# Last block of a four-block attention kernel: seven products of quarters for eight in the up-projection, softmax divided by GpSimd ahead of the transposes, new orders of work in all blocks

### What does this kernel compute?

```python
# L3, per sequence: D = 512, H = 16 heads of HD = 32, INNER = 2048
h  = layer_norm(x, ln1_w, ln1_b)
q, k, v = h @ q_w + q_b, ctx @ k_w + k_b, ctx @ v_w + v_b     # heads of 32
s  = einsum('bqhd,bkhd->bhqk', q, k) / sqrt(HD)               # masked over keys
o  = einsum('bhqk,bkhd->bqhd', softmax(s, axis=-1), v)
x  = x + o @ cproj_w + cproj_b
h2 = layer_norm(x, ln2_w, ln2_b)
out = x + gelu_tanh(h2 @ fc_w + fc_b) @ proj_w + proj_b        # 512 -> 2048 -> 512
```

### Which lines change?

In phase c the 16 `F` steps of a turn become 8 pairs `F0..F7`, `f0..f7`. A pair computes a product of 256 features by 512 tokens over 512 inputs as 2x2 quarters (128 features by 256 inputs, and 256 inputs by 256 tokens), by seven products of quarters in place of eight (Winograd's form). Its first four products are issued in `F`, its last three in `f`. GpSimd forms the sums of weight quarters (once at the start for one of them, in `g` and `G` for the others), VectorE the four sums of activation quarters (`T0`) and the sums of products (`F`, `f`). ScalarE's GELU is three instructions a pair.

The softmax takes its exponential on ScalarE right behind the maximum, eight instructions a unit with the row sum accumulated, VectorE inverts eight sums a row, and GpSimd multiplies ahead of the transposes; the products with ones are gone. The whitened rows use other tiles, and some steps are cut in four. The tables of all three phases have a new order.

```diff
@@ -151,11 +151,10 @@
     SLOTS = [
-        [("sc0", 0), ("ta3", -1), ("cT", 1), ("tb3", -1), ("k", 1), ("fs1", -2), ("pv3", -1), ("th0", -1), ("xT", 1), ("fTa1", -2), ("fTb1", -2),
-         ("xb1", -1)],
-        [("sc1", 0), ("o1", -1), ("ta0", 0), ("y1", -2), ("tb0", 0), ("f0", -1), ("v", 1), ("n1", -1), ("pv0", 0), ("fr0", -1), ("wy1", -2)],
-        [("sc2", 0), ("ta1", 0), ("tb1", 0), ("q0", 1), ("fs0", -1), ("pv1", 0), ("th1", -1), ("fTa0", -1), ("fTb0", -1), ("xb0", 0)],
-        [("sc3", 0), ("o0", 0), ("ta2", 0), ("y0", -1), ("tb2", 0), ("f1", -1), ("q1", 1), ("n0", 0), ("pv2", 0), ("fr1", -1), ("wy0", -1)],
+        [("sc0", 0), ("ta3", -1), ("cT", 1), ("tb3", -1), ("k", 1), ("xT", 1), ("fs1", -2), ("pv3", -1), ("th0", -1), ("fTa1", -2), ("xb1", -1), ("fTb1", -2)],
+        [("sc1", 0), ("o1", -1), ("y1", -2), ("ta0", 0), ("tb0", 0), ("f0", -1), ("pv0", 0), ("n1", -1), ("fr0", -1), ("v", 1), ("ta1", 0), ("wy1", -2)],
+        [("sc2", 0), ("tb1", 0), ("q0", 1), ("fs0", -1), ("pv1", 0), ("th1", -1), ("fTa0", -1), ("fTb0", -1)],
+        [("xb0", 0), ("o0", 0), ("ta2", 0), ("sc3", 0), ("y0", -1), ("tb2", 0), ("f1", -1), ("q1", 1), ("pv2", 0), ("n0", 0), ("fr1", -1), ("wy0", -1)],
     ]
     OFF = {s: off for slot in SLOTS for s, off in slot}
...
@@ -746,22 +745,22 @@
     LAG = {"p": 1, "l": 0, "f": -1, "e": -2}
     SLOTS_OF = [
-        [("e", "fv0"), ("p", "x2"), ("l", "v0x")],
-        [("e", "fv1"), ("p", "stats")],
-        [("l", "u"), ("l", "v0y"), ("l", "ut")],
-        [("p", "whiten"), ("f", "gn_mean"), ("p", "n1"), ("l", "v1"), ("l", "g0x"), ("f", "gn_var"), ("p", "shift")],
-        [("f", "gn_div"), ("l", "g0y"), ("l", "g1x"), ("l", "g1y"), ("f", "gate")],
-        [("p", "h"), ("l", "own0"), ("p", "a0")],
+        [("p", "x2"), ("e", "fv0"), ("l", "v0x")],
+        [("e", "fv1")],
+        [("l", "u"), ("p", "stats"), ("l", "v0y"), ("l", "ut")],
+        [("l", "g0x"), ("f", "gn_mean"), ("p", "whiten"), ("l", "v1"), ("f", "gn_var"), ("p", "n1")],
+        [("f", "gn_div"), ("p", "shift"), ("l", "g0y"), ("l", "g1x"), ("l", "g1y"), ("l", "own0"), ("f", "gate")],
+        [("p", "h"), ("p", "a0")],
         [],
         [("p", "a1")],
         [("f", "o0"), ("f", "o1")],
-        [("p", "td"), ("p", "sum3"), ("p", "k0x"), ("f", "stats")],
-        [("p", "sum2"), ("p", "w"), ("p", "k0y"), ("p", "k1x")],
-        [("f", "whiten"), ("p", "k1y"), ("f", "n2")],
-        [("p", "m4"), ("p", "r0"), ("l", "own1")],
-        [("f", "shift"), ("p", "r1"), ("p", "first")],
-        [("p", "uk"), ("f", "fk0")],
-        [("f", "fk1"), ("f", "fr0"), ("f", "fr1")],
+        [("p", "td"), ("p", "k0x"), ("f", "stats")],
+        [("f", "whiten"), ("p", "w"), ("p", "k0y"), ("p", "sum3")],
+        [("f", "n2"), ("p", "sum2"), ("p", "k1x"), ("p", "k1y"), ("f", "shift")],
+        [("p", "m4"), ("p", "r0")],
+        [("f", "fk0"), ("p", "r1"), ("p", "first"), ("l", "own1")],
+        [("f", "fr0"), ("p", "uk")],
+        [("f", "fk1"), ("f", "fr1")],
     ]
...
-    TABLE = """F0 hb w1 F1 F2 F3 n1 R0 q0 R1 q1 s0 R2 s1 R3 F4 t0 s2 F5 t1 p0 s3 F6 F7 t2 p1
-               q2 R4 s4 R5 t3 p2 s5 q3 R6 R7 t4 p3 s6 F8 F9 t5 p4 s7 F10 F11 t6 p5 R8 R9 t7 p6 R10 p7 R11
-               F12 o0 F13 o1 F14 o2 F15 o3 R12 w2 R13 n2 R14 R15""".split()
-    LAG = {s: 0 if s[0] in "FRh" else 1 for s in TABLE}
+    TABLE = """h0 F0 f0 h1 g2 h2 F1 G1 f1 G2 F2 h3 a0 f2 g3 G3 a1 R0 F3 R1 a2 a3 f3 w1 R2 n1 m0 g4 R3 G4 g5 F4
+               q0 f4 s0 e0 q1 s1 g6 R4 t0 s2 G5 e1 F5 p0 f5 e2 R5 t1 s3 R6 G6 p1 g7 t2 e3 q2 p2 R7 t3 s4 F6 p3
+               q3 e4 f6 s5 F7 G7 t4 f7 s6 e5 p4 R8 t5 e6 s7 R9 p5 R10 t6 e7 g0 R11 p6 t7 R12 p7 o0 g1 o1 o2 o3 w2
+               G0 R13 n2 T0 R14 R15""".split()
+    LAG = {s: 0 if s[0] in "FfRhgG" else 1 for s in TABLE}
+    LAG.update({s: 1 for s in ("g0", "g1", "G0")})
     ITEMS = {}
...
+            return tuple(fc_w[:, 2 * k:2 * k + 2, n * P:n * P + P] for k in range(2))
+        def part_of(u):
+            return fcT[u // 2 % 2][:, 2 * (u % 2):2 * (u % 2) + 2, :].rearrange("p m n -> p (m n)")
...
                     bank = fill(j, s, needs=[("t%d" % n, 1)])
-                    pe.wait_ge(ones_set.sem, 1)
                     if n == 0:
                         pe.wait_ge(*v_loaded(j, 16))
-                    for den in range(2):
-                        for b in range(2):
-                            for r in range(P // HD):
-                                head = c * P + r * HD
-                                w = ones[:, :] if den else v_tm[:, 2 * pair_ + b, head:head + HD]
-                                at = (2 * den + b) * T
-                                mm = nc.tensor.matmul(bank[HD * r:HD * r + HD, at:at + T], w, probsT[n % 2][:, 2 * r + b, :], start=True, stop=True)
+                    for b in range(2):
...
-                    linear(j, s, fc_w, n, xT2, "n2")
+                    fc_products(j, s, n)
+                elif s[0] == "f":
+                    fc_sums(j, n)
                 elif s[0] == "R":
                     part, g = divmod(n, G)
-                    bank = fill(j, s, needs=[("F%d" % (KC * part + KC - 1),)])
+                    bank = fill(j, s)
+                    pe.wait_ge(*gelu_done(j, 4 * part + 4))
                     for m in range(KC):
                         mm = nc.tensor.matmul(bank, fcT[part % 2][:, m, g * T:g * T + T], proj_w[:, KC * part + m, :], start=(m == 0), stop=(m == KC - 1))
                     mm.then_inc(*ring.filled.up())
-            run(pe, step, skipped(pe, None))
+            def product(bank, at, w, src, start=False, stop=False):
+                for k in range(2):
+                    mm = nc.tensor.matmul(bank[:, at * HALF:at * HALF + HALF], w[:, k, :], src[:, k, :], start=start and k == 0, stop=stop and k == 1,
+                                          skip_group_check=True)
+                return mm
+            def fc_products(j, s, u):
+                first, second = fill(j, s, 0), fill(j, s, 1)
+                left, (s1, s3) = fc_halves(2 * u)[0], (fc_s[u % 2][:, k, :, :] for k in range(2))
+                pe.wait_ge(fc_s2.sem, NF)
+                pe.wait_ge(*ln_t_step(j, 4))
+                product(first, 0, left, xT2[:, 0:2, 0:HALF], start=True)
+                product(first, 1, fc_halves(2 * u + 1)[0], ln_t[:, 1, :, :], stop=True).then_inc(*ring.filled.up())
+                pe.wait_ge(*fc_s_ready(j, 2 * u + 2))
+                product(second, 0, s1, ln_t[:, 0, :, :], start=True)
+                product(second, 1, s3, xT2[:, 0:2, HALF:], stop=True).then_inc(*ring.filled.up())
+            def fc_sums(j, u):
+                s = "F%d" % u
+                first, second = (pR[:, ring.bank(s, b), :] for b in range(2))
+                pe.wait_ge(*fc_s4_ready(j, u + 1))
+                pe.wait_ge(*fc_step(j, 3 * u + 1))
+                product(second, 0, fc_s4, xT2[:, 2:4, HALF:])
+                product(second, 1, fc_halves(2 * u + 1)[1], ln_t[:, 2, :, :], stop=True)
+                pe.wait_ge(*fc_step(j, 3 * u + 3))
+                product(first, 0, fc_halves(2 * u)[1], xT2[:, 2:4, 0:HALF], stop=True).then_inc(*fc_done.up())
+            run(pe, step, skipped(pe))
...
-                        drain(j, probsT[n % 2][:, 4 * b:4 * b + 4, :].rearrange("p h t -> p (h t)"), s, b, func=ACT.Exp)
-                elif s[0] == "F":
-                    part = n // KC
-                    if part >= 2:
-                        act.wait_ge(*full(j, "R%d" % (G * (part - 1) - 1)))
-                    elif (j + -1).exists():
-                        act.wait_ge(*full(j + -1, "R%d" % (G * (part + 3) - 1)))
-                    drain(j, fcT[part % 2][:, n % KC, :], s, func=ACT.Gelu_apprx_tanh, bias=col("L3_xattn_fc_b", n))
-
-            run(act, step, skipped(act, "act"))
+                        drain(j, probsT[n % 2][:, 4 * b:4 * b + 4, :].rearrange("p h t -> p (h t)"), s, b, func=ACT.Copy)
+                elif s[0] == "s":
+                    act.wait_ge(*max_found(j, n + 1))
+                    for u in range(UH):
+                        ins = nc.scalar.activation(S[n % 2][:, u, :], S[n % 2][:, u, :], ACT.Exp, bias=negmax[n % 2][:, u:u + 1], accum_out=esum[n % 2][:, u:u + 1])
+                    ins.then_inc(*summed.up())
+                elif s[0] == "f":
+                    part = part_of(n)
+                    bank = pR[:, ring.bank("F%d" % n, 0), :]
+                    def gelu(src, lo, hi, chunk):
+                        return nc.scalar.activation(part[:, lo * HALF:hi * HALF], src, ACT.Gelu_apprx_tanh, bias=col("L3_xattn_fc_b", 2 * n + chunk))
+                    act.wait_ge(*out(j, "F%d" % n, 1))
+                    gelu(bank[:, 0:HALF], 0, 1, 0).then_inc(*emptied["fc_sum"].up())
+                    gelu(part[:, HALF:2 * HALF], 1, 2, 0).then_inc(*gelu_done.up())
+                    gelu(part[:, 2 * HALF:], 2, 4, 1).then_inc(*gelu_done.up())
...
```

(157 more changed lines are left out.)

39 lines of the change are left out of this document (21 added, 18 removed).

### What did one profiled run look like?

The page is one execution under the profiler, slowest core; times in us unless marked ns, Lnnn a source line. Parts: engine busy times, 40 slices in busy tenths (PEclk is TensorE's granted clock), DMA queues, the critical chain, the costliest instruction groups (busy, mean ns, idle before and its releaser), DMA issues. The chain is left out here.

```text
span 4165.8 us, 75480 instructions
## 1 busy us (share of the span) xinstructions
PE 3964.3 (95%) x30176; PEld 2490.4 (60%) x30176; DVE 2253.5 (54%) x2705; ACT 1493.8 (36%) x2616; POOL 1407.9 (34%) x1178
## 2 busy tenths in 40 slices
PE   6999999996999999999999999978999999999998
PEld 5666666763666666666666666644544545545543
DVE  3666666663367777767777774325443443434420
ACT  2555555554144344444444433212222322212220
POOL 2333334331255555555555553102121121211210
PEclk8999999998999999999999999989999999999999
DMA  3221222212320010000110002132011010110100
GB/s 103 77 85 64 81 72 80 73 55 80 135 80 31 31 42 31 31 31 33 41 38 31 31 31 90 66 125 91 1 42 42 1 41 7 36 42 1 42 11 10
DMA packets 123614, 211.78 MB, mean 51 GB/s; under 512 B 19296, under 2 KB 39776, under 8 KB 121760
## 3 DMA queue, kind: packets, MB, share of 16 engines
q1 hardware_dynamic: 120736, 200.80, 14.1%
q10 hardware_dynamic: 2560, 6.29, 0.4%
HBM read 125.24 MB, written 67.11 MB: 46 GB/s over the span
## 5 line engine op out<-in xcount | busy, mean ns | idle before, releaser
L2103 PE MATMUL c_pR<-c_proj_w,c_fcT 128*128 128x512 f32 x1024 | 460.2, 598 | 7.2 <-PEq L1953 3.2
L2043 PE MATMUL c_pR<-s_Wfr,c_fc_w 128*128 128x512 f32 x1024 | 456.1, 596 | 4.9 <-ACTq L1953 1.9
L1651 DVE COPY_PREDICATED b_A<-b_mask,b_pS 128x2048 f32<-128x2048 uint32 x96 | 304.4, 3171 | 184.4 <-PE b_pS L1306 183.4
L708 POOL TENSOR_TENSOR a_S<-a_S,a_negmax 128x2048 f32<-128x2048 f32 x64 | 231.0, 3609 | 475.5 <-DVE a_negmax L642 475.5
L1804 POOL TENSOR_TENSOR b_R<-b_R,b_Wh 128x512 f32<-128x512 f32 x192 | 219.1, 1141 | 503.5 <-PE b_pS L1306 503.5
L2043 PEld LDWEIGHTS c_pR<-s_Wfr,c_fc_w 128*128 128x128 f32 x1024 | 192.0, 190 | 241.5 <-issue 238.1
L2103 PEld LDWEIGHTS c_pR<-c_proj_w,c_fcT 128*128 128x128 f32 x1024 | 189.5, 190 | 234.9 <-issue 223.7
L2214 DVE TENSOR_TENSOR c_res<-c_res,c_pR 128x512 f32<-128x512 f32 x128 | 88.0, 687 | 407.4 <-PE c_pR L2103 382.6
L2240 POOL TENSOR_TENSOR c_S<-c_S,c_negmax 128x1024 f32<-128x1024 f32 x64 | 121.3, 1896 | 528.5 <-DVE c_negmax L2186 528.5
L1306 PE MATMUL b_pS<-b_R,b_kT 32*128 32x128 f32 x6144 | 227.4, 284 | 41.9 <-POOL b_kT L1809 27.6
L1306 PEld LDWEIGHTS b_pS<-b_R,b_kT 32*128 32x128 f32 x6144 | 190.5, 187 | 126.7 <-issue 76.5
(11 more groups left out here) (262 smaller groups left out, 7879.2 us busy)
## 6 DMA issues: line engine op xcount, KB each, us to landing
a_c<-ctx SPq DMA_DIRECT2D x16, 512.0 KB, 3.6
a_x<-x SPq DMA_DIRECT2D x16, 512.0 KB, 4.6
a_kexp<-a_kT SPq DMA_DIRECT2D x512, 16.0 KB, 1.8
mid_cT<-a_cT SPq DMA_DIRECT2D x16, 512.0 KB, 3.0
a_xl<-x SPq DMA_DIRECT2D x32, 256.0 KB, 3.1
a_cl<-ctx SPq DMA_DIRECT2D x32, 256.0 KB, 3.7
mid_x<-a_xl SPq DMA_DIRECT2D x32, 256.0 KB, 2.5
mid_wy<-a_wy SPq DMA_DIRECT2D x32, 256.0 KB, 2.1
```

What stands on the lines that cost most here:

```text
L708: nc.gpsimd.tensor_tensor(S[n % 2][:, :, :], S[n % 2][:, :, :], negmax[n % 2][:, :].unsqueeze(2).to_broadcast([P, RH, T]), ALU.add)\
L1651: nc.vector.copy_predicated(A[:, :, :].rearrange("p q (n two h) -> p q n two h", two=2, h=h)[:, :, :, 1, :], masks[h][:, :].bitcast(U32).r ...
L2043: mm = nc.tensor.matmul(bank, w[:, c, at * P:at * P + P], src[:, c, :], start=(c == 0), stop=(c == KC - 1))
L2103: mm = nc.tensor.matmul(bank, fcT[part % 2][:, m, g * T:g * T + T], proj_w[:, KC * part + m, :], start=(m == 0), stop=(m == KC - 1))
```

### How fast was the old version?

| | us |
|---|---|
| median of 3 runs | 4158.98 |
| lowest and highest | 4158.3, 4162.31 |
| the profiled execution | 4167.61 |
| its span | 4165.8 |
| TensorE busy in the span | 3964.3 (95%) |
| VectorE busy | 2253.5 (54%) |
| ScalarE busy | 1493.8 (36%) |
| GpSimd busy | 1407.9 (34%) |

### Faster or slower?

Change in run time: +0.76%.

The changed kernel takes 4195.72 us (median of 4 runs, 4192.8 to 4197.52) against 4160.65 us for the kernel before (median of 4, 4158.3 to 4168.31): ratio 1.0076, 95% interval 1.0063 to 1.0089. By the medians it is 35 us slower, by the interval 26 to 37 us, where 43 us faster was forecast. In the two profiled executions the spans are 4165.8 and 4192.3 us, 26.5 us apart.

The account below looks back on a forecast made before the run. TensorE was taken to bound phase c. Work shed, waits, edges and new orders summed as -86 + 35 + 20 - 12 = -43 us, giving 4116 us, between 4065 and 4165; faster 0.76, same 0.09, slower 0.15.

Parts of the forecast that it names:

- the work taken off TensorE: Phase c: seven products of quarters and no products with ones shed 46 and 40 us of TensorE work, together 86 us.
- waits: Phase c's full turns: TensorE waits 7 us a turn, some 50 us over seven at worst; 35 counted, its queue hiding part.
- the edges: First turn's attention and last turn's MLP have no partner, and the scores-to-transposes chain is eight exponentials longer: 20 us more.
- the orders: Phases a and b: the new orders may win back part of idle time like 44 us in 500; 12 us counted.
- the up-projection: Phase c: 1024 matmul records, 457 us, become 1792 narrower ones, 411 us, by seven products of quarters: 46 us less.
- the products with ones: Phase c: their 1024 records at 0.039 us each go away, 40 us less for TensorE.
- the sums ahead of the first three second halves of a pair: Phase c, f0 to f2: each follows straight on its F and waits about 1 us for a sum over 512 PSUM values.
- one bank freed late: Phase c, F7: needs a bank that f6 frees only after two sums and a GELU, about 2 us.
- the last norm: Phase c, ahead of n2: four o steps in a row outrun VectorE, about 2 us.
- The slower case that I named: Phase c's 64 units: late transposes and f steps behind VectorE's masks, 1 us each: 4244 us at worst, half 4180; slower 0.15.

### Why was the prediction wrong?

**The main cause: one job put ahead of another on GpSimd.** The changed kernel is 35 us slower than the kernel before because GpSimd, ahead of all its steps of the last phase, waits for the MLP weights and forms sixteen sums of weight quarters. The first norm of the phase needs GpSimd's standard deviation, so TensorE stands for 48.3 us from the phase's first instruction to its first matmul, against 8.0 before. In the trace GpSimd starts the sums at 2804.84 us, 29.7 us after the phase began, works on them for 12 us, and only then serves the norm at 2816.80:

```profile
2804.84 0.72 POOL L2351 TENSOR_TENSOR c_fc_w<-c_fc_w 128x256 f32<-128x256 f32 x1 [68.98 <-DMA c_proj_w<-L_xattn_proj_w]
```

With these sums and their wait alone moved behind the units of the first attention, the kernel took 4155.31 us, 40.4 less, and was 0.2% faster than the kernel before (ratio 0.998, interval 0.9971 to 0.999). This is the step of the prediction that failed: it had no term for GpSimd's work at the start of the phase, which put it at nothing, and it cost 40 us. The diff showed the loop and its wait; I looked for waits in the turns and did not ask what stands first in each engine's program.

**The whole sum.** The forecast was -86 us for the work taken off TensorE, +35 for waits, +20 for the edges and -12 for the orders, together -43. Between the two profiled executions, 26.5 us apart, the same terms are -59, +44, +26 and -24.5, with +40.3 for the start of the phase. The 26 us of the edges are what the other terms leave. So of some 70 us between the forecast and the traces the missing term is 40 and the work taken off is 27; waits and edges add 9 and 6, and the orders took 12 back.

**Orders of the first phases: right in sign, too small.** I counted 12 us of idle time won back, a guess at a part. The new orders alone, with the statistics tile freed earlier, took 23.2 us off the kernel before (4140.49 us, ratio 0.994, interval 0.9924 to 0.9957). That it came out larger hid a part of the other misses.

**TensorE's shed work: right in mechanism, too large.** I counted 86 us, 10.8 a turn. In a steady turn, by the starts of successive matmuls, the up-projection went from 55.3 to 50.3 us (5.0; I had 5.8), and the products with v and with ones from 8.1 to 4.7 us (3.4; I had 5.0). The rest grew by 1.0. That is 7.4 us a turn, 59 us over eight. Two things were too large in the 5.0 us for the products with ones. Their busy time divided by the count, 0.039 us, holds the overlap with their neighbours; by successive starts they took 0.034 us, 4.4 us a turn. And the products with v that stay behind rose from 3.7 to 4.7 us a turn.

**Waits in the full turns: the places mostly right, the discount wrong.** I priced 7 us a turn, from three places: the sums ahead of the first three second halves of a pair (`f0` to `f2`), one bank freed late, and the last norm. I counted only 35 us over seven turns, as a part would be hidden. Measured are 6.2 us a turn, 44 us: 3.3 for the sums, 1.6 for two banks, 0.5 for the last norm, where I had 2, 0.6 for transposes that wait for GpSimd's product, and 0.3 for the first norm. Ahead of the first three nothing was hidden: they waited 0.97 to 0.98 us each, where I had priced 1 us. The sixth, which has short matmuls ahead of it, waited 0.41 us (rows of the kernel after, for `f0` and `f5`):

```profile
3089.53 1.10 PE L2128 MATMUL c_pR<-s_Wfr,c_fc_s 128*128 128x256 f32 x4 [0.98 <-DVE c_fcT L2287]
...
3154.26 1.10 PE L2128 MATMUL c_pR<-s_Wfr,c_fc_s 128*128 128x256 f32 x4 [0.41 <-DVE c_fcT L2287]
```

With the first three second halves moved later, so that other large matmuls stand between, a second tile for the weight sum that they need, and the weight sums of the start moved as above, the kernel took 4123.61 us, 31.7 less than with the start mended alone, and a steady turn went from 162.4 to 158.6 us. In the kernel as it was changed a steady turn won 7.4 us of matmul time and lost 6.2 of them to waits.

**Edges: right in kind, somewhat too small.** I counted 20 us for the first turn's attention and the last turn's MLP. From the first matmul to the first add of the output projection the time went from 65.1 to 76.1 us, and the first and last stretches around the steady turns lost 6.1 us more. These 17 us already hold the work taken off in two turns, -15, and the waits of one, +6; with them taken out the edges cost 26 us. In the first attention the chain from scores to transposes is longer, above all by ScalarE: eight exponentials of 0.388 us, each with 0.187 us to read out its sum, are 4.6 us a unit. TensorE waited 10.5 us for GpSimd's product there, 7.3 before, and 9.3 us for the drained probabilities.

**The slower case that I named was not the one that came.** It was late transposes at every unit and second halves that stand behind VectorE's masks. Transposes waited 0.6 us a turn, not 8, and the second halves 3.3 us, not 8.

**The first attention: waits and a lower clock.** With the start mended, the last phase still costs 15 us against the new orders alone, 11 of them in the first attention. The two rows are that attention, from its first matmul to its first `o` mark, in the kernel with the orders alone and in the one with the start mended. Behind the stretch stand its length, the busy times and counts of TensorE, its weight loads, VectorE, ScalarE and GpSimd, and then TensorE's mean granted clock:

```profile
2781.90:2847.00 65.10, 50.97 (x504) 32.36 (x504) 41.12 (x34) 14.97 (x24) 19.79 (x9) 0.85 0.41 153
2784.20:2860.50 76.30, 54.20 (x377) 33.63 (x378) 25.62 (x35) 39.53 (x152) 29.21 (x27) 0.69 0.32 120
```

TensorE stood for 22.1 us in place of 14.1, 8.0 more. It was also busy for 3.2 us longer, although the products with ones, 5.8 us there, were gone: the matmuls that both kernels have took 9.0 us more, a factor of 1.20, at a mean granted clock of 0.69 for 0.85, a factor of 1.23. So the waits cost 8 us and the slower matmuls 9, and leaving out the products with ones gave 5.8 back. That the lower clock is what slowed the matmuls is read from the two factors; no run held it apart.

**What stays open.** With the up-projection by eight products again, and the start free of the weight sums, the kernel took 4177.32 us, 22 more than with seven: seven products are worth having in this order. But that run had waits of its own, 4.6 us a turn, while the kernel before had none in its own order. What eight products with the new softmax would take in an order of their own was not tried, nor was the new softmax alone.

### What carries over to other kernels?

Where a change adds preparation, look first at where it stands in its engine's program and at what the first critical step wants from that engine: here 12 us of sums and a wait for weights, ahead of the first norm, cost 40 us. Where one engine is busy for the whole of a stretch, a scheme that saves it work but makes it wait for a sum by another engine can lose much of the saving unless other work of its own stands between the two; moving three steps, with a second tile for what they need, was worth 32 us. And what leaving short matmuls out gives back is read from the starts of their neighbours, not from their group's busy time.

### What did the runs show of the hardware that was not expected?

VectorE was held up where GpSimd worked from SBUF beside it. In the kernel before, the scaling of the mask limit took VectorE 4.62 us beside GpSimd's 4.63 us addition, and 4.62 to 4.64 us in each of the eight turns. In the kernel after, a GpSimd sum of weight quarters of 0.91 us ran there in seven of the eight turns, and the same instruction took 0.83 to 0.84 us; in the eighth it took 1.37 us beside an addition of 1.38 us. A pair of each timeline, before and after:

```profile
2807.60 4.63 POOL L2237 TENSOR_TENSOR s_Wv<-s_Wv,s_wyg 128x2048 f32<-128x2048 f32 x1 [0.96 <-DVE c_c_xn L2157]
2807.89 4.62 DVE L2171 TENSOR_SCALAR c_limit<-c_limit 128x512 f32<-128x512 f32 x1
```

```profile
3125.12 0.91 POOL L2339 TENSOR_TENSOR c_fc_s<-c_fc_w 128x256 f32<-128x256 f32 x1
3125.48 0.83 DVE L2229 TENSOR_SCALAR c_limit<-c_limit 128x512 f32<-128x512 f32 x1
```

The corner sum of a pair of the up-projection (VectorE's sum of two tiles in SBUF), 0.42 us by its median, took 1.54 us when GpSimd had started an addition of 1.27 us 0.02 us ahead of it, in the kernel after:

```profile
3090.00 1.27 POOL L2318 TENSOR_TENSOR c_res<-s_Wv,s_wyg 128x512 f32<-128x512 f32 x1
3090.02 1.54 DVE L2290 TENSOR_TENSOR c_fcT<-c_fcT 128x256 f32<-128x256 f32 x1
```

In all 24 such cases, the sixteen scalings of the two kernels and eight corner sums of the kernel after, VectorE's instruction ended 0.28 to 0.29 us behind GpSimd's, whatever the length of either. The Trainium skill, page "SBUF — State Buffer", section "SBUF: two separate sides", says that VectorE and GpSimd share a pair of ports by an exclusive lock, which the one that starts first holds for its whole instruction while the other is blocked. The traces agree in that VectorE never ended before GpSimd. An estimate by that rule, with all of VectorE's work behind GpSimd's, gives 1.25 + 0.42 = 1.67 us for the corner sum; it took 1.54, so a part of its 0.42 us was not added.
